# Normalisation, group-norm placement and negated maxima moved between VectorE and ScalarE in the mixing layers

## The edit

Four things are altered in the mixing layers. First, the four normalisations (x to xn, x to xn2, ctx to cn, x3 to xnb) move from VectorE to ScalarE: VectorE still makes the statistics, now also the negated mean, and the reciprocal of the deviation; ScalarE multiplies the two into a shift and applies scale and shift. Second, ScalarE instead of VectorE copies the group norm's reciprocals into their blocks and the two first columns of the shifted tiles. Third, the maximum pass of part c writes its values negated, so the multiplication by -1 behind it goes. Fourth, the four order strings are new. The signal names follow.

```diff
 TAKE = {
-    "tensor": "rrcrrcabbrrbarrbrrcrarrrabararrabarcbararcaacbraabcrbbbrrrbb",
-    "scalar": "ccbbabaacabbbcrrbcacarbabcarbrbaaarrbb",
-    "vector": "rrrrcrbrbarrararcrrarrcrrrracaarrabrabcrbbrbrbrrrcabr",
-    "gpsimd": "rrrrrrrrbrrrrarrrrcaacaaaa",
+    "tensor": "rarrcracrrbbrrbararabrrcrraabrrrabraarbcraacrabcarbcbbrbrrbb",
+    "scalar": "rccaacbbaababcbbbcarrarbcrbacarbrcrbabaarrbb",
+    "vector": "rrrcararbrbrrrarrcrraarrrrcaacrrabrbrcbrbrbrrbrcbar",
+    "gpsimd": "rrrrrrrrrrrrarrrrabaacacaa",
 }
...
+        shift = sb("shift", [P, 4, 2, MJ])
...
         # ScalarE
+            def normalise(dst, src, n, inv):
+                for j in range(MJ):
+                    act.activation(shift[:, n, 1, j:j + 1], shift[:, n, 0, j:j + 1], ACT.Copy, scale=inv[:, j:j + 1])
+                act.drain()
+                for j in range(MJ):
+                    last = act.activation(dst[:, j, :], src(j), ACT.Identity, bias=shift[:, n, 1, j:j + 1], scale=inv[:, j:j + 1])
+                return last
...
+                yield "xn"
+                act.wait_ge(VA.sem, VA.at(g, "rs"))
+                normalise(xn, x_tile(g), 0, rs).then_inc(AA.sem, AA.one("xn"))
                 yield "ctxT"
                 act.wait_ge(PA.sem, PA.at(g, "ctx"))
                 if later(g):
                     act.wait_ge(GA.sem, GA.at(g - 1, "ctx"))
-                    act.wait_ge(VR.sem, VR.at(g - 1, "row"))
+                act.copy(xs[:, :, :, 0:1], seq2(chan(A0))[:, :, :, 1:2])
                 act.copy(ctxT[:], chan(A0)).then_inc(AA.sem, AA.one("ctxT"))
...
             def part_r(g):
+                yield "row"
+                act.copy(xs2[:, :, :, 0:1], seq2(ctxT[:])[:, :, :, 0:1]).then_inc(AR.sem, AR.one("row"))
                 yield "sq"
...
+                yield "blocks"
+                act.wait_ge(VR.sem, VR.at(g, "gn rs"))
+                for b in range(MB):
+                    own = slice(32 * b, 32 * b + 32)
+                    last = act.copy(blocks[own, b, :], gsd[own, 1, :])
+                last.then_inc(AR.sem, AR.one("blocks"))
...
+                yield "xn 1"
+                act.wait_ge(VR.sem, VR.at(g, "rs 1"))
+                normalise(xn2, x_tile(g), 1, rs1).then_inc(AR.sem, AR.one("xn 1"))
...
+                yield "cn"
+                act.wait_ge(VB.sem, VB.at(g, "rs"))
+                normalise(cn, lambda j: cinb[:, j, :], 2, rsb[:, 0]).then_inc(AB.sem, AB.one("cn"))
...
+                yield "xn 2"
+                act.wait_ge(VC.sem, VC.at(g, "rs 2"))
+                if later(g):
+                    act.wait_ge(PC.sem, PC.at(g - 1, "out 2"))
+                normalise(xnb, lambda j: x3[:, j, :], 3, rsb[:, 1]).then_inc(AC.sem, AC.one("xn 2"))
...
         # VectorE
                 for j in range(MJ):
-                    last = ve.bn_aggr(mean_var[:, j, :], stat[:, j, :])
-                return last
-            def normalise(dst, src, mean_var, dev, inv):
-                ve.reciprocal(inv, dev)
-                ve.drain()
-                for j in range(MJ):
-                    last = ve.tensor_scalar(dst[:, j, :], src(j), mean_var[:, j, 0:1], inv[:, j:j + 1],
-                                            ALU.subtract, ALU.mult)
-                return last
+                    ve.bn_aggr(mean_var[:, j, :], stat[:, j, :])
+                ve.drain()
+                return ve.tensor_reduce(shift[:, n, 0, :], mean_var[:, :, 0:1], AX, ALU.max, negate=True)
...
-                normalise(xn, x_tile, mv, sd[:], rs[:]).then_inc(VA.sem, VA.one("xn"))
-                yield "prev"
-                ve.wait_ge(AA.sem, AA.at(g, "ctxT"))
-                ve.tensor_copy(xs[:, :, :, 0:1], seq2(ctxT[:])[:, :, :, 1:2])
+                ve.reciprocal(rs[:], sd[:]).then_inc(VA.sem, VA.one("rs"))
...
-                yield "row"
-                ve.wait_ge(AA.sem, AA.at(g, "ctxT"))
-                ve.tensor_copy(xs2[:, :, :, 0:1], seq2(ctxT[:])[:, :, :, 0:1]).then_inc(VR.sem, VR.one("row"))
...
-                ve.reciprocal(gsd[:, 1, :], gsd[:, 0, :])
-                ve.drain()
-                for b in range(MB):
-                    own = slice(32 * b, 32 * b + 32)
-                    last = ve.tensor_copy(blocks[own, b, :], gsd[own, 1, :])
-                last.then_inc(VR.sem, VR.one("gn rs"))
+                ve.reciprocal(gsd[:, 1, :], gsd[:, 0, :]).then_inc(VR.sem, VR.one("gn rs"))
...
-                    ve.tensor_reduce(red2[:, 2, at], ps[:, C0:C0 + 2, :].rearrange("p o (h e) -> p (o h) e", e=E), AX, ALU.max)
-                    ve.drain()
-                    ve.tensor_scalar(red2[:, 0, at], red2[:, 2, at], -1.0, None, ALU.mult).then_inc(VC.sem, VC.one(f"neg2 {j}"))
+                    ve.tensor_reduce(red2[:, 0, at], ps[:, C0:C0 + 2, :].rearrange("p o (h e) -> p (o h) e", e=E), AX, ALU.max,
+                                     negate=True).then_inc(VC.sem, VC.one(f"neg2 {j}"))
```

More of the change, by code:

```diff
@@ L258, in mixers @@
                    + ["decay in", "k", "v", "r", "decay out", "g"])
-        AA = Steps(sem("scalar_a_steps"), ["sd", "ctxT", "xs", "th", "dl", "kT", "v hi", "rT", "decay e", "wsh", "gate tanh"])
-        VA = Steps(sem("vector_a_steps"), ["mv", "xn", "z"] + [f"mixp {i}" for i in range(MIX)] + ["gate"])
+        AA = Steps(sem("scalar_a_steps"), ["sd", "xn", "ctxT", "xs", "th", "dl", "kT", "v hi", "rT", "decay e", "wsh", "gate tanh"])
+        VA = Steps(sem("vector_a_steps"), ["mv", "rs", "z"] + [f"mixp {i}" for i in range(MIX)] + ["gate"])
         GA = Steps(sem("gpsimd_a_steps"), ["ctx"] + [f"mix {i}" for i in range(MIX)] + ["v lo"])
@@ L263, in mixers @@
                    + ["bonus", f"collect {S - 1}", "mean", "var", "wide", "out", "x1", "ffn k", "ffn r", "ffn v"])
-        AR = Steps(sem("scalar_r_steps"), ["sq", "gn sd", "affine", "sd 1", "xs 1", "kk", "ffn tanh"])
-        VR = Steps(sem("vector_r_steps"), ["row", "ruk"] + [x for d in D for x in (f"kv {d}", f"scan {d}")]
-                   + ["bonus v", "att", "cen", "gn rs", "scaled", "y", "mv 1", "xn 1", "xr", "x2"])
+        AR = Steps(sem("scalar_r_steps"), ["row", "sq", "gn sd", "blocks", "affine", "sd 1", "xn 1", "xs 1", "kk", "ffn tanh"])
+        VR = Steps(sem("vector_r_steps"), ["ruk"] + [x for d in D for x in (f"kv {d}", f"scan {d}")]
+                   + ["bonus v", "att", "cen", "gn rs", "scaled", "y", "mv 1", "rs 1", "xr", "x2"])
         GR = Steps(sem("gpsimd_r_steps"), ["first 0"] + [x for d in D for x in ([f"first {d + 1}"] if d + 1 < S else []) + [f"read {d}"]])
         PB = Steps(sem("tensor_b_steps"), ["a", "x2", "k", "v", "q", "scores 0", "scores 1", "probs 0", "probs 1", "heads", "out", "mm", "ml"])
-        AB = Steps(sem("scalar_b_steps"), ["sd", "aT", "x2T", "ke", "v1", "q", "exp 0", "exp 1", "probsT 0", "probsT 1", "oT", "mmT", "mlT"])
-        VB = Steps(sem("vector_b_steps"), ["mv", "cn", "in 0", "less 0", "in 1", "less 1", "probs 0", "probs 1", "x3"])
+        AB = Steps(sem("scalar_b_steps"), ["sd", "cn", "aT", "x2T", "ke", "v1", "q", "exp 0", "exp 1", "probsT 0", "probsT 1", "oT", "mmT", "mlT"])
+        VB = Steps(sem("vector_b_steps"), ["mv", "rs", "in 0", "less 0", "in 1", "less 1", "probs 0", "probs 1", "x3"])
         GB_ = Steps(sem("gpsimd_b_steps"), ["mask"])
         PC = Steps(sem("tensor_c_steps"), ["mn", "s2 0", "s2 1", "p2 0", "p2 1", "mo", "out 2"])
-        AC = Steps(sem("scalar_c_steps"), ["sd", "mnT", "exp2 0", "exp2 1", "p2T 0", "p2T 1", "moT"])
-        VC = Steps(sem("vector_c_steps"), ["xn 2", "neg2 0", "neg2 1", "sum2 0", "sum2 1", "x4"])
+        AC = Steps(sem("scalar_c_steps"), ["sd", "xn 2", "mnT", "exp2 0", "exp2 1", "p2T 0", "p2T 1", "moT"])
+        VC = Steps(sem("vector_c_steps"), ["rs 2", "neg2 0", "neg2 1", "sum2 0", "sum2 1", "x4"])
         GC = Steps(sem("gpsimd_c_steps"), ["p2 0", "p2 1"])
@@ L391, in part_a @@
                 yield "x"
-                pe.wait_ge(VA.sem, VA.at(g, "xn"))
+                pe.wait_ge(AA.sem, AA.at(g, "xn"))
                 if later(g):
@@ L493, in part_r @@
                 yield "wide"
-                pe.wait_ge(VR.sem, VR.at(g, "gn rs"))
+                pe.wait_ge(AR.sem, AR.at(g, "blocks"))
                 for c in HALVES:
@@ L501, in part_r @@
                 yield "x1"
-                pe.wait_ge(VR.sem, VR.at(g, "xn 1"))
+                pe.wait_ge(AR.sem, AR.at(g, "xn 1"))
                 turn_tiles(R0, xn2).then_inc(PR.sem, PR.one("x1"))
@@ L515, in part_b @@
                 yield "a"
-                pe.wait_ge(VB.sem, VB.at(g, "cn"))
+                pe.wait_ge(AB.sem, AB.at(g, "cn"))
                 if later(g):
@@ L590, in part_c @@
                 yield "mn"
-                pe.wait_ge(VC.sem, VC.at(g, "xn 2"))
+                pe.wait_ge(AC.sem, AC.at(g, "xn 2"))
                 for j in range(MJ):
@@ L648, in affine_turned, with x_tile @@
                 return last
+            def normalise(dst, src, n, inv):
[5 more added lines that the diff above has]
+                return last
```

(34 more changed lines are left out.)

## What the kernel has to compute

```python
# layer 0: time mixing with a recurrence over 64 tokens, then a feed-forward mix
xn = _ln(x, ln1_w, ln1_b)
sx = _token_shift(xn, state[:, i1])            # the row before the first token comes from ctx
...                                            # w, r, k, v, g from x5 = xn + sx * (maa + lora)
def step(s, rkvw):
    a = k_t[:, :, :, None] * v_t[:, :, None, :]
    out = jnp.einsum('bhk,bhkd->bhd', r_t, u * a + s)
    return (a + w_t[:, :, :, None] * s, out)
_, outs = jax.lax.scan(step, s0, xs)
a4 = att.reshape(b, l, H, S)                   # group norm over the 8 channels of a head
m = jnp.mean(a4, axis=-1, keepdims=True)
var = jnp.mean((a4 - m) ** 2, axis=-1, keepdims=True)
att = ((a4 - m) * jax.lax.rsqrt(var + EPS)).reshape(b, l, E) * gn_w + gn_b
x = x + att * g @ Wo.T
xn2 = _ln(x, ln2_w, ln2_b)
sx2 = _token_shift(xn2, state[:, i0])
x = x + jax.nn.sigmoid(xr @ ffn_Wr.T) * (kk @ ffn_Wv.T)
# layer 1: masked cross-attention on a layer norm of ctx
a = _layer_norm(audio_kv, ln_gamma, ln_beta)
attn = jax.nn.softmax(jnp.where(mask, Q @ K * scale, -inf), axis=-1)
x = x + jnp.tanh(gate) * (attn @ V @ Wo.T)
# layer 2: attention over channels between two instance norms
Mn = _conv1x1(Wn, bn, _inorm(x_c)); Mm = _conv1x1(Wm, bm, _inorm(x_s))
A = jax.nn.softmax(jnp.einsum('bct,bcs->bts', Mn, Mm), axis=-1)
x = _conv1x1(Wo, bo, jnp.einsum('bcs,bts->bct', Ml, A)) + x_c
```

## Baseline

| | |
|---|---|
| time, median of 3 runs | 1777.37 us (1775.37 to 1777.82) |
| the profiled execution: its time, and its span | 1780.01 us, 1778.2 us |
| TensorE busy, over the span | 1595.6 us (90%) |
| VectorE busy | 1067.6 us (60%) |
| ScalarE busy | 699.8 us (39%) |
| GpSimd busy | 361.7 us (20%) |
| first work of the fourth layer on the chain that ended last | 712.90 us |
| L1029, the maxima times -1 on VectorE, x16, up to 720 us | 6.7 us |
| L878 and L903, first columns copied on VectorE, x16, up to 720 us | 3.8 us |

### Its profile

The page is one execution under the profiler, slowest core; times in us unless marked ns, Lnnn a source line. Parts: engine busy times, 40 slices in busy tenths (PEclk is TensorE's granted clock), DMA queues, the critical chain, the costliest instruction groups (busy, mean ns, idle before and its releaser), DMA issues.

```text
span 1778.2 us, 37007 instructions
## 1 busy us (share of the span) xinstructions
PE 1595.6 (90%) x15408; PEld 1342.9 (76%) x15408; DVE 1067.6 (60%) x1797; ACT 699.8 (39%) x1185; POOL 361.7 (20%) x360
## 2 busy tenths in 40 slices
PE   6778988888988875699999999998999989999898
PEld 3556665666666653588998999987889979999787
DVE  3677888788788852455544544457554444445664
ACT  2334444444535453333332333354333333333532
POOL 2441514243241310301110111011101110140000
PEclk9988999999899886899999999999999999999999
DMA  6000000000000010100000000000000001000000
GB/s 189 7 7 7 7 13 1 13 0 12 0 6 6 1 46 1 60 2 31 31 28 6 31 31 31 2 31 31 1 31 31 31 12 68 31 1 2 1 25 24
DMA packets 25965, 39.56 MB, mean 22 GB/s; under 512 B 11648, under 2 KB 20704, under 8 KB 23264
## 3 DMA queue, kind: packets, MB, share of 16 engines
q1 hardware_dynamic: 25824, 37.46, 6.4%
HBM read 35.36 MB, written 2.10 MB: 21 GB/s over the span
## 4 chain that ended last, share of the span: by engine, by line
PE 54%; DVE 3%; ACT 1%; issue 1%; DVEq 1%
PE ps L1297 32%; PE ps L1338 10%; PE ps L1323 4%; PE ps L1406 3%; PE ps L1438 2%; PE ps L1312 1%; DVE h_lo L1593 1%; PE ps L1305 1%; DVE h_hi L1591 1%; DVE xn L1584 0%; ACT xn L1483 0%; DVEq L1592 0%; DVE v L1629 0%; DVE xres L1612 0%; DVE st L1571 0%
## 5 line engine op out<-in xcount | busy, mean ns | idle before, releaser
L1612 DVE TENSOR_TENSOR xres<-ps,xres 128x1024 f32<-128x1024 f32 x64 | 78.4, 1225 | 275.5 <-PE ps L1338 275.5
L1495 ACT ACTIVATE c_hi<-ps,hb 128x512 fp32r<-128x512 f32 x128 | 81.1, 685 | 267.9 <-PE ps L1323 267.9
L1270 POOL CAST w_hi<-early 128x2048 fp32r<-128x2048 f32 x15 | 28.5, 1900 | 736.4 <-PE ps L1338 730.5
L1297 PE MATMUL ps<-w_hi,ctx_hi 128*128 128x256 f32 x512 | 149.1, 291 | 1.3 <-ACT k3T L1513 1.3
L1338 PE MATMUL ps<-w_hi,c_hi 128*128 128x256 f32 x512 | 144.4, 282 | 6.6 <-DVE c_lo L1603 6.6
L1629 DVE TENSOR_TENSOR v<-ps,vb 128x512 f32<-128x512 f32 x128 | 87.8, 690 | 94.6 <-PE ps L1297 94.6
L1297 PE MATMUL ps<-w_lo,ctx_hi 128*128 128x256 f32 x512 | 144.0, 281 | 0.0
L1338 PE MATMUL ps<-w_hi,c_lo 128*128 128x256 f32 x512 | 143.9, 281 | 0.0
L1297 PE MATMUL ps<-w_hi,ctx_lo 128*128 128x256 f32 x512 | 143.8, 281 | 0.0
L1338 PE MATMUL ps<-w_lo,c_hi 128*128 128x256 f32 x512 | 143.8, 281 | 0.0
L1297 PE MATMUL ps<-h_hi,w_hi 128*128 128x512 f32 x256 | 110.0, 429 | 31.6 <-DVE h_lo L1593 15.1
(11 more groups left out here) (243 smaller groups left out, 4059.4 us busy)
## 6 DMA issues: line engine op xcount, KB each, us to landing
early<-in_w SPq DMA_DIRECT2D x16, 1024.0 KB, 4.9
early<-in_vrows SPq DMA_DIRECT2D x16, 256.0 KB, 5.0
cin<-in_ctx SPq DMA_DIRECT2D x8, 256.0 KB, 2.8
wsq<-in_sq SPq DMA_DIRECT2D x1, 2048.0 KB, 8.4
cinb<-in_ctx SPq DMA_DIRECT2D x8, 256.0 KB, 2.7
xn<-in_fc SPq DMA_DIRECT2D x2, 1024.0 KB, 9.3
out<-xres SPq DMA_DIRECT2D x4, 512.0 KB, 2.9
xres<-in_x SPq DMA_DIRECT2D x1, 1792.0 KB, 9.7
```

What stands on the lines that cost most here:

```text
L1297: last = pe.matmul(out, a, b, start=n == 0, stop=n == len(every) - 1)
L1495: act.activation(c_hi[:, hd].rearrange("p (a x) -> p a x", a=2), ps[:, BC:BC + 2, hd * GT // 2:(hd + 1) * GT // 2], ACT.Identity, bias=hb[ ...
L1612: ve.tensor_tensor(xres[:, tiles(g), :], ps[:, BO:BO + 2, :].rearrange("p a (b x) -> p (a b) x", x=E), xres[:, tiles(g), :], ALU.add).then ...
```

## Forecast, written ahead of the run

The prediction took VectorE's work in the mixing layers' steady part as the bound. Of some 60 to 65 us net shed there, about two thirds, 44 us, would be seen, giving 1733 us, range 1706 to 1766 us.

## Timing with the edit

Change in run time: -2.4%.

The changed kernel takes 1733.62 us (median of 4 runs, 1731.78 to 1734.11) against 1776.37 us: ratio 0.9758, 95% interval 0.9741 to 0.9775, so 2.4% faster. The profiled execution has a span of 1729.7 us (1778.2 before).

The account below looks back on a forecast made before the run.

Parts of the forecast that it names:

- VectorE is the fullest of the engines that work in strict order: Mixing layers, steady part: VectorE busy 82.14 us of 100, ScalarE 45.62; VectorE work shed between two scans shortens the turn.
- The copies of the group norm's reciprocals: Mixing layers, over eight turns: VectorE sheds these copies, 26.6 us.
- The four normalisations: Mixing layers, over eight turns: VectorE sheds 11.6 + 11.4 + 7.6 + 7.5 = 38.1 us of normalising passes.
- Net, 60 to 65 us of VectorE time go: Mixing layers: VectorE's shed work, less 11 us for 32 added reductions with their drains, is some 60 to 65 us.
- ScalarE takes it without becoming the limit: Mixing layers: 64 normalising passes and about 110 small ones add some 65 us; ScalarE stays under 70% busy.
- Two thirds of the freed time are seen, 44 us: Mixing layers: about two thirds of the freed VectorE time, 44 us, shortens the kernel; the rest turns into waits.
- The slower outcome, normalisations stuck in ScalarE's order: Mixing layers: normalisations queue on ScalarE, each delaying its chain over 2 us beyond VectorE's gain; near 1790 us; slower 0.09.

## Afterwards

### Why the prediction had the right time for largely the wrong reason

The predicted 1733 us met the measured 1733.62, by luck: the mechanism behind it carries the smaller part of the gain. **The main cause is the new order of the parts' steps, more than the work that left VectorE: the kernel before with the new order alone took 1746.25 us (ratio 0.9818), three quarters of the gain (ratio 0.9758 with both); the moves alone, in the old order, took 1756.37 us (ratio 0.9881), half of it. The largest single piece shown is a collision: exchanging one pair of neighbours in VectorE's order, with nothing else changed, took the kernel before to 1754.69 us (ratio 0.9876), half of the gain.** The pair put four small copies, for which TensorE waits, ahead of the signal that sets GpSimd going, so that they take 0.78 us instead of 4.9 in a turn, TensorE's gap falls from 4.48 us to 0.30, and the eight transposes behind it run at a granted clock of 1.00 in place of 0.50 (1.09 us in place of 1.92).

Point by point:

- *VectorE is the fullest of the engines that work in strict order, so what it sheds in the steady part shortens the turn.* This is the step that failed. TensorE works in a fixed order too, and was fuller (87.8 us of 100 against 82.1). In the five full turns, the stretch in which all four parts of the pipeline are in flight, VectorE was busy for 326.9 us before, 276.7 with the moves alone in the old order and 303.9 with the new order alone; these stretches lasted 399.1, 368.1 and 361.4 us. The kernel with the least VectorE work is not the shortest. For the same 2324 products TensorE's busy time went from 345.6 to 322.1 us and its idle time from 53.5 to 27.0: the 50.0 us won in these turns are waits that went and products that ran at a higher clock, most of them without any operation moved (322.4 and 39.0 with the order alone).
- *The copies of the group norm's reciprocals are 26.6 us of VectorE's work.* They were 5.9 us of work and about 21 us of delay beside GpSimd. Their mean of 830 ns for a 32x64 copy, when the reciprocal of the whole 128x64 tile ahead of them took 538 ns, should have been the hint; with the pair exchanged the mean is 186 ns. Put back on VectorE in the new order they cost nothing: 1730.03 us, ratio 0.9731 (0.9707 to 0.9756).
- *The four normalisations are 38.1 us, and stand between the scans of the recurrence.* Here the step held in part. Put back on VectorE in the new order they cost 5 us by the medians (1739.00 us; the intervals overlap, 0.9752 to 0.9801 against 0.9741 to 0.9775) and 9.6 us in the five full turns, where VectorE took back 16.9. The second scan of a turn then begins 5.82 us behind the first in place of 3.60, and TensorE waits 20.8 us in place of 8.6 for the products that follow the scans.
- *Net, 60 to 65 us of VectorE time go.* The size was right: 66.4 us over the kernel (1067.6 to 1001.2), although some 21 us of it were the copies' delay, and about 11 us came back on two softmax products that now run in part beside GpSimd (means of 1225 ns before, 1581 and 1560 after).
- *ScalarE takes it without becoming the limit.* Right: 218.3 us busy of 349.1, 63%; it gained 34.0 us in the five turns, where the forecast's 65 us over eight turns make 41. The wide passes took 593 ns (0.56 us forecast), the one-column ones 287 ns (0.29), the reductions on VectorE 155 ns ahead of their drains (0.35 with them).
- *Two thirds of the freed time are seen, 44 us.* 49.9 us were won in the mixing layers, but the rule behind it has no ground: the moves alone freed 50.3 us of VectorE in the full turns and won 31.0 there, and the order alone freed 23.1 and won 37.7.
- *The four order strings* had no term in the sum at all, and the document's title leaves them out too, though they are the larger part. A change whose description says that the order is laid out anew wanted a term for it, and the profile offered it: TensorE's waits view had the copies as its first row, 20.3 us in the five turns.
- *The slower outcome, normalisations stuck in ScalarE's order,* did not come: TensorE's waits for normalised tiles fell from 13.0 us in the five turns to 0.2.

The two halves are not additive. The moves alone, in the old order, gave ratio 0.9881, and with the order's 0.9818 that would be 3.0% where both gave 2.4%: each removes the same wait for the copies, the one by taking them to ScalarE (the wait fell from 20.3 to 8.9 us), the other by taking them out of GpSimd's way (to 3.7).

What GpSimd does to VectorE's passes, by the traces: the 32 copies before took 182 to 191 ns with no GpSimd pass beside them and 666 to 1504 with one. Of the 32 softmax products after the change, which read two tiles from SBUF, the 20 with no GpSimd pass beside them took 1.22 to 1.23 us and the 12 beside one 2.09 to 2.19. The reductions between them took 1.20 to 1.22 us either way. The Trainium skill, "SBUF — State Buffer", section "Who interferes with whom", says that VectorE and GpSimd share a pair of SBUF ports, that a copy can take the pair exclusively while the loser waits in full, that a two-input pass with both inputs in SBUF meets GpSimd's reads there, and that a reduction on trn2 never does. The durations agree with this; the ports themselves show in no run here.

Not settled: which part of the new order gives the roughly 8 to 10 us beyond the exchanged pair (0.9876 to 0.9818). In the full turns it is 15.0 us (376.4 to 361.4), 10.8 of them busy time of TensorE at a higher granted clock (0.97 to 0.99); 2.9 us are lost again in the stretch ahead of these turns. Of the last 0.6% beyond the order (0.9818 to 0.9758), 12.4 us in the full turns, the normalisations carry the larger part in the profiled executions (9.6 us) and 5 us by the medians; the copies carry none of it; the first columns' copies and the negated maxima were not tried by themselves.

### What to carry to other kernels

When a small operation's mean is several times what its size asks for, ask what ran beside it before you count it as work to be moved; putting it ahead of the signal that releases the other engine can be worth as much as taking it away (here ratio 0.9876 for one exchanged pair, 0.9881 for all the moves). In a kernel woven from in-order queues, read TensorE's own waits in the steady stretch first, and add to each gap the slower products behind it. A change that moves work and lays the order anew needs the two crossed before either is given the credit, all the more when the forecast came true.

### What the runs showed of the hardware

- A 32x64 fp32 copy on VectorE took 182 to 193 ns with GpSimd quiet and 666 to 1504 ns beside GpSimd's passes; the same copy on ScalarE took 242 ns at the mean. A 128x1024 product of two SBUF tiles took 1.22 to 1.23 us with GpSimd quiet and 2.09 to 2.19 us beside it; a reduction of 128x1024 took 1.20 to 1.22 either way.
- A TensorE gap of 4.48 us was followed by eight transposes in 1.92 us where they took 1.09 without it; the granted clock over those transposes was 0.50 (1.2 GHz) against 1.00 (2.4 GHz). It stayed at 1.00 through the gap and fell about 0.4 us into the products behind it; from 384.2 to 387.2 us it was 0.50, and from 387.8 us 1.00 again. With the gap closed, the stretches behind it took 6.9 us less of TensorE's busy time over five turns, on top of the 18.8 us of waiting for the copies that went. The Trainium skill, "TensorE: Matmul & The Clock Gate", section "HAM oscillation — how this bites in real kernels", describes waits between bursts of products after which each burst starts at the lower level; this trace agrees in the main, with a gap made by VectorE and not by a transfer, and with the fall just behind the start of the burst.
- A negated reduction of the maxima took what the plain one did: 1205 ns against 1201.
